# Ten late recurrent outputs move behind the next attention's queries, two at a time

## The chip, the cores and the metric

One core of one Trainium2 chip runs the whole program. The metric is the device time of one execution in microseconds; less is better. TensorE is PE, VectorE is DVE, ScalarE is ACT, GpSimd is POOL, SyncE is SP (it only issues DMAs here). Each engine works through its own instructions strictly in the order written, and stops at a semaphore wait until another engine has counted it up.

## The reference, cut to what matters

Two decoder layers over x of 2 x 1024 tokens with 256 channels (16 tiles of 128 tokens). Two of the six sublayers matter, both in layer 1. The first is a gated linear recurrence with quantised weights; its output is a normalised, quantised product with w_o. The second is a cross attention, 16 heads of width 16 over 154 context rows.

```python
h = ft * h + (1.0 - ft) * it                                   # scan over the tokens
o = _rmsnorm(o, g_norm_w) * g * jax.nn.sigmoid(g)
x = x + _bitlinear(o, w_o, nw_o)                               # "the outputs", one per tile
...
q = _split_heads(_layernorm(x) @ Wq + bq)                      # "the queries"
weights = softmax(q @ k / sqrt(16)); x = x + (weights @ v) @ Wo + bo
```

The scale of the quantised output needs the largest value of each token and the root of its sums.

## The kernel before, in words

`build` (L2871) runs the stages one after another; each stage is one block of five instruction streams, and a block ends on all engines before the next begins. The change touches two stages.

**The recurrent block** (`recurrent`, L1724) is one loop over steps k on every engine, 29 of them (`STEPS = NT + LAG`, L1730, with NT = 16 tiles and LAG = 13). Step k turns tile k+1 on PE, makes its products, and carries tile k-1 through the scan, k-2 through the way back, k-3 through maximum and sums. `out_scales` (L1981) runs on DVE after step 10 for tiles 0 to 7 and after step 18 for tiles 8 to 15. The output of tile o goes at step o + 13: POOL rounds it (L1803), PE transposes it (L1825), ACT evicts it (L1898), PE multiplies with w_o (L1831), DVE adds it to x (L2052) and takes the statistics of the next layer norm (`tile`, L128, which leaves the mean of a tile to the next call). So steps 16 to 28 hold no scan any more, only outputs.

The next attention hooks into the same steps (`nx` is a `CrossNarrow`, L3373): `pool_step`, `tensor_step`, `scalar_step` and `vector_step` are called at the end of each step. They split its weights in a high and a low part at steps 15 to 17 and make **pair 0** (tiles 0 and 1) at steps 18 to 24: root and reciprocal of the variance, normalisation on POOL (L3476), transposes (`turn_x`, L3524), high part on ACT (`high_x`), low part on DVE (`low_x`), twelve matmuls (`queries`, L3536), high and low part of the result (`high_q`, `low_q`). All of it passes through one PSUM bank, `Q_BANK` = 5. Then twelve DMAs lay the queries out in `qd` (`query_copies`, L3428), eight issued by SP and four by ACT.

**The attention block** (`run`, L3726) takes the other pairs 1 to 7 and all 16 tiles. Per tile: scores, maximum on DVE, exponential on ACT, a gather on POOL (L3781), turns on PE copied by ACT and DVE, the weighing (L3835), back, normalised, again, and output. PE, ACT and DVE follow an order that `order` (L3638) works out when the program is built: a list of items, each with an engine, an assumed duration and the items it needs; always the item that can start first goes next, with a small handicap for some kinds, and where several can start at once the one listed first. Scores of tile 2g need `laid` g, the copies of pair g; pair g's `high_q` goes behind the scores of tile 2g-3 (L3683), since `qd` has room for two pairs. SP issues the copies pair by pair, and after pair 1 the loads of the next stage.

## Time and profile before

| what | us |
| --- | --- |
| median of 3 runs (1425.46 to 1433.2) | 1432.91 |
| the profiled execution | 1432.4 |
| its span | 1430.7 |
| PE busy, of the span | 1296.7 (91%) |
| DVE busy | 1010.1 (71%) |
| ACT busy | 882.9 (62%) |
| POOL busy | 457.0 (32%) |
| recurrent block, first PE instruction | 808.19 |
| attention block, first DVE instruction | 917.14 |
| next block, first PE instruction | 1089.12 |
| a query copy, from issue to landing (median) | 2.0 |

The span is the program on the chip; the profiled execution's own time has 1.7 us around it. Views of the profile used here: the chain of waits that ended last; busy time by stretch; waits, which say whose instruction stood still and for whom; and the instructions of one engine in order of time, where a bracket gives the idle time before one and who ended it. The granted clock is PE's: 0.50 is 1.2 GHz, 1.00 is 2.4 GHz. Durations in the lists overlap by a tail that the next instruction does not wait for.

### The profile page before, as it was taken

To read this page: it belongs to the slowest core of one execution; us is meant where nothing else is said; L and a number is where in the kernel's file an instruction comes from. 1 tells how busy PE (TensorE), PEld (TensorE's weight loads), DVE (VectorE), ACT (ScalarE), POOL (GpSimd) and SP (SyncE) were. 2 spreads that over 40 slices of the span, in tenths; PEclk is the share of its full clock that TensorE was granted. 3 is DMA by queue.
4 is the path that set the end of the run, shared out by engine and by line. 5 is a ranking of instruction groups with operands and counts; after the bars stand their busy time and mean duration, and the time that the engine had idled before them with its cause. 6 is when DMAs were issued, how large, how long until landed. Compare 5 with 4: busy or idle time off the path is not lost. (4 is left out here: it accounts for less than half of the span.)

```text
span 1430.7 us, 27678 instructions
## 1 busy us (share of the span) xinstructions
PE 1296.7 (91%) x9691; PEld 1037.2 (72%) x9691; DVE 1010.1 (71%) x2014; ACT 882.9 (62%) x2215; POOL 457.0 (32%) x628
## 2 busy tenths in 40 slices
PE   4979999999699999989999866689988699999997
PEld 3534444436599999977888654578877699999995
DVE  4687878734566665556788687578875688888773
ACT  4427666774476666645121467478873688888883
POOL 5311222218444333326000356311100244444430
PEclk8979999999899999999999987599998799999998
DMA  4655422200000000003000210022203577777755
GB/s 91 189 122 138 68 46 47 47 1 5 30 2 2 1 2 1 2 6 121 1 0 1 75 24 1 23 62 47 51 10 107 187 232 232 232 233 233 230 158 188
DMA packets 97916, 116.15 MB, mean 81 GB/s; under 512 B 23549, under 2 KB 83187, under 8 KB 97779
## 3 DMA queue, kind: packets, MB, share of 16 engines
q1 hardware_dynamic: 88323, 99.83, 25.7%
q0 software_dynamic: 4416, 12.06, 2.6%
q10 hardware_dynamic: 5040, 2.49, 0.7%
q8 instruction: 78, 1.28, 0.4%
q14 instruction: 59, 0.48, 0.1%
HBM read 88.47 MB, written 16.55 MB: 73 GB/s over the span
## 5 line engine op out<-in xcount | busy, mean ns | idle before, releaser
L827 ACT ACTIVATE sa_probs<-ps 128x512 f32<-128x512 f32 (+1 forms) x304 | 154.5, 577 | 87.6 <-PE ps L780 86.4
L851 DVE TENSOR_REDUCE sa_top<-ps 128x2 f32<-128x1024 f32 (+3 forms) x160 | 171.8, 1114 | 40.9 <-PE ps L756 25.5
L2738 PE MATMUL ps<-me_h,me_w_parts 128*128 128x256 f32 x1104 | 140.9, 288 | 4.8 <-issue 2.9
L2738 PEld LDWEIGHTS ps<-me_h,me_w_parts 128*128 128x128 f32 x1104 | 137.3, 193 | 6.4 <-issue 3.1
L2752 PE MATMUL ps<-me_w_parts,me_mid 128*128 128x256 f32 x1104 | 136.3, 283 | 0.0
L2752 PEld LDWEIGHTS ps<-me_w_parts,me_mid 128*128 128x128 f32 x1104 | 132.4, 188 | 0.0
L3246 ACT ACTIVATE room<-ps,cx_top 128x154 f32<-128x154 f32 x256 | 96.6, 391 | 35.4 <-DVE cx_top L3295 34.9
L2819 DVE TENSOR_TENSOR me_w_parts<-me_chunk,me_w_parts 128x1024 fp32r<-128x1024 f32 x92 | 110.4, 1222 | 9.9 <-ACT me_w_parts L2779 8.3
L2803 ACT ACTIVATE me_full<-ps,me_b 128x256 f32<-128x256 f32 x184 | 95.2, 518 | 34.7 <-PE ps L2738 34.5
L2849 DVE TENSOR_TENSOR me_mid<-me_full,me_mid 128x256 fp32r<-128x256 f32 x184 | 89.9, 506 | 34.7 <-ACT me_mid L2805 34.6
L3125 POOL TENSOR_TENSOR room<-room 128x512 f32<-128x512 f32 x64 | 67.1, 1049 | 140.7 <-DVE room L3303 140.6
L753 PE MATMUL ps<-sa_k,sa_q 96*128 96x512 bf16 (+3 forms) x384 | 99.1, 342 | 4.8 <-DVE sa_top L851 3.3
L2697 POOL DMA_INDIRECT moe_results<-me_result,mp_target x46 | 53.0, 1151 | 155.5 <-DVE me_result L2837 149.1
L2779 ACT ACTIVATE me_w_parts<-me_chunk 128x1024 fp32r<-128x1024 f32 x92 | 100.1, 1148 | 0.0
L2805 ACT ACTIVATE me_mid<-ps,me_b 128x256 fp32r<-128x256 f32 x184 | 96.4, 524 | 0.0
L1498 PE MATMUL ps<-f_w_high,f_hid 128*128 128x512 f32 (+1 forms) x320 | 91.5, 371 | 2.0 <-DVE x L1660 2.0
L3295 DVE TENSOR_REDUCE cx_top<-ps 128x2 f32<-128x308 f32 x128 | 59.7, 470 | 46.7 <-PE ps L3165 46.0
L780 PE MATMUL ps<-sa_q,sa_k 99*128 99x512 bf16 (+3 forms) x384 | 89.4, 333 | 1.5 <-DMA sa_q<-sa_neg 0.9
L3910 ACT ACTIVATE cn_p<-ps,cn_top 128x154 f32<-128x154 f32 x256 | 79.1, 409 | 7.6 <-DVE cn_top L3964 7.4
L794 PE MATMUL ps<-sa_probs,v_all 128*32 128x512 f32 (+3 forms) x768 | 81.6, 498 | 1.8 <-ACT sa_o_raw L834 1.1
L753 PEld LDWEIGHTS ps<-sa_k,sa_q 96*128 96x128 bf16 x384 | 35.1, 100 | 62.8 <-DVE sa_top L851 32.5
L724 POOL TENSOR_SCALAR_AFFINE_SELECT sa_probs<-sa_probs 128x512 f32<-128x512 f32 x64 | 40.8, 637 | 103.2 <-ACT sa_probs L827 101.6
(466 smaller groups left out, 3370.5 us busy)
## 6 DMA issues: line engine op xcount, KB each, us to landing
me_chunk<-in_L_ffn_W_dram SPq DMA_DIRECT2D x92, 512.0 KB, 4.1
sa_k<-scr_k SPq DMA_DIRECT2D x48, 128.0 KB, 4.5
sa_q<-scr_q SPq DMA_DIRECT2D x96, 64.0 KB, 4.7
cn_qd<-cn_qh SPq DMA_DIRECT2D x60, 64.0 KB, 2.0
scr_q<-room SPq DMA_DIRECT2D x6, 512.0 KB, 5.6
scr_k<-room SPq DMA_DIRECT2D x6, 512.0 KB, 5.8
me_b<-in_L_ffn_b_dram SPq DMA_DIRECT2D x23, 128.0 KB, 3.6
x<-in_x_dram SPq DMA_DIRECT2D x4, 512.0 KB, 6.0
```

The lines of the kernel that those rows point to most:

```text
L753: last = pe.matmul(out[:, a:a + w], self.q_st[0:96, slot, half, h0 + j, q0:q0 + P], self.k_st[0:96, slot, h0 + j, k0:k0 + w], start=True, ...
L827: act.activation(probs[:, step % self.PROBS, h0:h0 + many, 0:w], src[:, :, 0:w], ACT.Exp, scale=DH ** -0.5).then_inc(exped.sem, 1)
L851: dve.tensor_reduce(top2[:, k % 2, k0 // 512, h0:h0 + many, sb % HBLK], src[:, :, 0:w], AX.X, ALU.max).then_inc(freed.sem, 1)
L1498: last = pe.matmul(ps[:, O_BANK + n % RING, 0:w], hid[:, g % 2, net, m, part, cols], wt[:, m, w0:w0 + w], start=(i == 0), stop=(i == len(t ...
L2738: last = pe.matmul(ps[:, MID + n % 4, 0:RT], w[:, u % 2, 0, i, DM * k + P * b:DM * k + P * b + P], h[:, u % 2, j, k, :], start=(m == 0), s ...
L2752: last = pe.matmul(ps[:, OUT + n % 2, 0:D], mid[:, u % 2, b, i, P * a:P * a + P], w[:, u % 2, 1, j, D * b:D * b + D], start=(m == 0), stop ...
L2779: act.activation(part(n, 0), chunk[:, n % BUF, :], ACT.Copy).then_inc(w_high.sem, 1)
L2803: act.activation(full[:, n % 4, :], ps[:, MID + n % 4, 0:RT], ACT.Relu, bias=col).then_inc(s_full.sem, 1)
L2805: act.activation(mid[:, u % 2, b, 0, :], ps[:, MID + n % 4, 0:RT], ACT.Relu, bias=col).then_inc(high.sem, 1)
L2819: dve.tensor_tensor(part(n, 1), chunk[:, n % BUF, :], raw(part(n, 0)), ALU.subtract).then_inc(w_low.sem, 1)
L2849: dve.tensor_tensor(mid[:, u % 2, b, 1, :], full[:, n % 4, :], raw(mid[:, u % 2, b, 0, :]), ALU.subtract).then_inc(low.sem, 1)
L3246: last = act.activation(p[:, h + i, :], ps[:, S_BANK + n % SR, M * i:M * i + M], ACT.Exp, bias=top[:, t % 2, h + i:h + i + 1], accum_out=d ...
```

## The change

The recurrent loop gets 19 steps with outputs (tiles 0 to 5) and three tail steps that only serve the attention. Pair 0 moves to steps 15 to 18 and pair 1 (tiles 2 and 3) is made at steps 18 to 21; their normalisation goes from POOL to DVE, at the beginning of a step. The weights are split at steps 2 to 4. `whole` takes statistics and mean of a tile at once.

The other ten outputs (tiles 6 to 15) go into the attention block, in five windows of two: window g holds tiles 2g+4 and 2g+5 and goes after `low_q` of pair g, in the same bank 5, and the turn of pair g+1 waits for its second add. POOL rounds a window's two outputs after the gather of an even tile. In place of ACT's root and DVE's reciprocal, the reciprocal root of the variance of two tiles is made by a chain of 17 small POOL instructions from a bit-shifted first guess, five times, after the gather of an odd tile (`o_rstd`). `order` gets items for all of it. Rounded rows, scales, w_o and a constant move into memory that outlives the recurrent block. The POOL constants of the next stage go from tile 3 to tile 11. In the cut below, lines that were only taken out are mostly left out (the listing above has them), and every engine's loop gets the longer range.

```diff
+    def whole(self, dve, t, final, n):
+        dve.wait_ge(final.sem, final.at(n))
+        if t >= 2:
+            dve.wait_ge(self.averaged.sem, self.averaged.at(t - 1))
+        dve.bn_stats(self.stats[:, t % 2, :], self.c.x[:, t, :]).then_inc(self.measured.sem, 1)
+        self.average(dve, t)
...
-    STEPS = NT + LAG
+    STEPS = NT + 3
+    EARLY = STEPS - LAG
...
+                pool.tensor_copy(nx.w_o[:, :, :], wt[:, 3, :, :]).then_inc(s["kept"].sem, 1)
+                pool.tensor_copy(nx.magic[:, :], magic[:, :]).then_inc(s["kept"].sem, 1)
+                for k in range(STEPS + nx.TAIL):
...
+                    if 0 <= k + 3 - LAG < EARLY:
...
+                    if k < STEPS:
+                        products(k)
...
+                    nx.vector_first(dve, k)
...
+                    if LAG <= k < STEPS:
...
+                            c.rowstat.whole(dve, o - 1, s["added"], o)
+                        if o == EARLY - 1:
+                            c.rowstat.whole(dve, o, s["added"], EARLY)
...
+    TAIL = 3
+    KEPT = NT - 10
+    WINDOWS = {g: range(2 * g + 4, 2 * g + 6) for g in range(1, 6)}
+    PARTS = tuple((t, t + 2) for t in range(6, NT, 2))
...
     def pool_step(self, pool, k):
...
-        if k == 15:
+        if k == 2:
...
             pool.tensor_scalar(self.wq[:, :, :], self.wq[:, :, :], DH ** -0.5, None, ALU.mult).then_inc(s["scaled"].sem, 1)
-        if k == 16:
+        if k == 3:
...
             pool.tensor_tensor(self.wol[:, :, :], self.wo[:, :, :], raw(self.woh[:, :, :]), ALU.subtract
...
-        if k == 17:
+        if k == 4:
...
             pool.tensor_tensor(self.wql[:, :, :], self.wq[:, :, :], raw(self.wqh[:, :, :]), ALU.subtract
...
-        if k in (19, 20):
...
-        if k == 19:
+        if k == 21:
...
-        if k == 21:
...
-        if k in (22, 23):
...
+        if k in (16, 19):
+            self.turn_x(pe, (k - 16) // 3)
+        if k in (17, 20):
+            for m in range(KD):
+                self.queries(pe, (k - 17) // 3, m)
     def turn_x(self, pe, g):
...
+        if g - 1 in self.WINDOWS:
+            self.wait(pe, "o_add", self.WINDOWS[g - 1][-1] + 1 - self.KEPT)
...
-        if k == 15:
+        if k == 2:
...
             act.activation(self.woh[:, :, :], self.wo[:, :, :], ACT.Copy).then_inc(s["o_high"].sem, 1)
-        if k == 16:
+        if k == 3:
...
             act.activation(self.wqh[:, :, :], self.wq[:, :, :], ACT.Copy).then_inc(s["q_high"].sem, 1)
+        if k in (15, 18):
+            a = slice(0, 2) if k == 15 else slice(2, 6)
+            self.wait(act, "shifted", 1 if k == 15 else 2)
+            act.activation(self.sd[:, a], self.ve[:, a], ACT.Sqrt).then_inc(s["rooted"].sem, 1)
+        if k in (16, 19):
+            self.high_x(act, (k - 16) // 3)
+        if k in (17, 20):
+            self.high_q(act, (k - 17) // 3)
...
-        if k == 21:
...
             self.query_copies(act, 0, 2)
...
     def vector_step(self, dve, k):
...
-        if k == 18:
...
-        if k == 19:
...
+        if k in (15, 18):
+            a = slice(0, 2) if k == 15 else slice(2, 6)
+            dve.wait_ge(self.c.rowstat.averaged.sem, self.c.rowstat.averaged.at(a.stop))
+            dve.tensor_scalar(self.ve[:, a], mv[:, a, 1], EPS, None, ALU.add).then_inc(s["shifted"].sem, 1)
+        if k in (16, 19):
+            self.low_x(dve, (k - 16) // 3)
+        if k in (17, 20):
+            self.low_q(dve, (k - 17) // 3)
+    def vector_first(self, dve, k):
+        if k in (16, 19):
+            i, a = (k - 16) // 3, slice(0, 2) if k == 16 else slice(2, 6)
+            self.wait(dve, "rooted", i + 1)
+            dve.reciprocal(self.rstd[:, a], self.sd[:, a]).then_inc(self.s["inverted"].sem, 1)
+            self.wait(dve, "inverted", i + 1)
+            self.normal(dve, a.start)
+            self.normal(dve, a.start + 1)
+    def normal(self, dve, t):
+        dve.tensor_scalar(self.xn[:, t % 4, :], self.c.x[:, t, :], self.c.rowstat.mv[:, t, 0:1], self.rstd[:, t:t + 1],
+                          ALU.subtract, ALU.mult).then_inc(self.s["xn"].sem, 1)
+    def o_round(self, pool, o):
+        pool.tensor_scalar(self.zo[:, o, :], self.zo[:, o, :], self.times_o[:, o:o + 1], ROUND, ALU.mult, ALU.add
+                           ).then_inc(self.s["o_round"].sem, 1)
+    def o_turn(self, pe, o):
+        n = o - self.KEPT
+        self.wait(pe, "o_round", n + 1)
+        for g, tiles in self.WINDOWS.items():
+            if o == tiles[0]:
+                self.wait(pe, "ql", g + 1)
+        if n:
+            self.wait(pe, "o_add", n)
+        for d in range(KD):
+            last = pe.transpose(self.c.ps[:, self.Q_BANK, P * d:P * d + P], self.zo[:, o, P * d:P * d + P], self.c.ident[:, :])
+        last.then_inc(self.s["o_turn"].sem, 1)
+    def o_evict(self, act, o):
+        n = o - self.KEPT
+        self.wait(act, "o_turn", n + 1)
+        act.activation(self.qt[:, :], self.c.ps[:, self.Q_BANK, 0:D], ACT.Identity, bias=self.magic[:, 1:2]
+                       ).then_inc(self.s["o_evict"].sem, 1)
+    def o_product(self, pe, o):
+        self.wait(pe, "o_evict", o - self.KEPT + 1)
+        for d in range(KD):
+            last = pe.matmul(self.c.ps[:, self.Q_BANK, D:2 * D], self.qt[:, P * d:P * d + P], self.w_o[:, d, :],
+                             start=(d == 0), stop=(d == KD - 1))
+        last.then_inc(self.s["o_product"].sem, 1)
+    def o_add(self, dve, o):
+        n, s, x = o - self.KEPT, self.s, self.c.x[:, o, :]
+        self.wait(dve, "o_product", n + 1)
+        dve.scalar_tensor_tensor(x, self.c.ps[:, self.Q_BANK, D:2 * D], self.unit_o[:, o:o + 1], x, ALU.mult, ALU.add
+                                 ).then_inc(s["o_add"].sem, 1)
+        self.wait(dve, "o_add", n + 1)
+        if n >= 2:
+            self.wait(dve, "o_mean", n - 1)
+        dve.bn_stats(self.o_stats[:, n % 2, :], x).then_inc(s["o_seen"].sem, 1)
+        self.wait(dve, "o_seen", n + 1)
+        dve.bn_aggr(self.c.rowstat.mv[:, o, :], self.o_stats[:, n % 2, :]).then_inc(s["o_mean"].sem, 1)
+    def o_var(self, dve, i):
+        a, s = slice(*self.PARTS[i]), self.s
+        self.wait(dve, "o_mean", self.PARTS[i][1] - self.KEPT)
+        dve.tensor_scalar(self.ve[:, a], self.c.rowstat.mv[:, a, 1], EPS, None, ALU.add).then_inc(s["o_var"].sem, 1)
+        self.wait(dve, "o_var", i + 1)
+        dve.tensor_scalar(self.half[:, a], self.ve[:, a].bitcast(I32), 1, None, ALU.arith_shift_right).then_inc(s["o_half"].sem, 1)
+    def o_rstd(self, pool, i):
+        a, s, link = slice(*self.PARTS[i]), self.s, self.o_link
+        v, y, w = self.ve[:, a], self.guess[:, a], self.work[:, a]
+        def then(instruction):
+            instruction.then_inc(link.sem, 1)
+            pool.wait_ge(link.sem, link.next())
+        self.wait(pool, "o_half", i + 1)
+        then(pool.tensor_scalar(y.bitcast(I32), self.half[:, a], -1.0, float(0x5f3759df), ALU.mult, ALU.add))
+        for n in range(4):
+            then(pool.tensor_tensor(w, y, y, ALU.mult))
+            then(pool.tensor_tensor(w, w, v, ALU.mult))
+            then(pool.tensor_scalar(w, w, -0.5, 1.5, ALU.mult, ALU.add))
+            if n < 3:
+                then(pool.tensor_tensor(y, y, w, ALU.mult))
+        pool.tensor_tensor(self.rstd[:, a], y, w, ALU.mult).then_inc(s["inverted"].sem, 1)
...
-            add(("gather", t, 0), "POOL", 1.0, [("exp", t, ns - 1)] + ([("turn", t - 2, 4)] if t >= 2 else []))
+            if t == 0:
+                for o in self.WINDOWS[1]:
+                    add(("o_round", o, 0), "POOL", 0.46, [])
+            add(("gather", t, 0), "POOL", 1.0, [("exp", t, ns - 1)] + ([("turn", t - 2, 4)] if t >= 2 else [])
+                + ([("o_round", self.WINDOWS[1][-1], 0)] if t == 0 else [])
+                + ([("o_round", self.WINDOWS[t // 2 + 2][-1], 0)] if t % 2 and t // 2 + 2 in self.WINDOWS else [])
+                + ([("o_rstd", t // 2 - 1, 0)] if t % 2 == 0 and 0 < t // 2 <= len(self.PARTS) else []))
+            if t % 2 == 0:
+                for o in self.WINDOWS.get(t // 2 + 2, ()):
+                    add(("o_round", o, 0), "POOL", 0.46, [("gather", t, 0)])
+            elif t // 2 < len(self.PARTS):
+                add(("o_rstd", t // 2, 0), "POOL", 4.7, [("gather", t, 0), ("o_var", t // 2, 0)])
...
-        for g in range(1, NPAIR):
-            add(("turn_x", g, 0), "PE", 0.42, [("normal", t, 0) for t in (2 * g, 2 * g + 1) if t >= 4]
...
+                add(("normal", t, 0), "DVE", 0.36, ([("turn_x", t // 2 - 2, 0)] if t >= 8 else [])
+                    + [("o_rstd", i, 0) for i, part in enumerate(self.PARTS) if part[0] <= t < part[1]])
+        def window(g, before):
+            for o in self.WINDOWS.get(g, ()):
+                add(("o_turn", o, 0), "PE", 0.24, [("o_round", o, 0)] + before
+                    + ([("o_add", o - 1, 0)] if o > self.KEPT else []))
+                add(("o_evict", o, 0), "ACT", 0.38, [("o_turn", o, 0)])
+                add(("o_product", o, 0), "PE", 0.24, [("o_evict", o, 0)])
+                add(("o_add", o, 0), "DVE", 0.85, [("o_product", o, 0)])
+                for i, part in enumerate(self.PARTS):
+                    if o == part[1] - 1:
+                        add(("o_var", i, 0), "DVE", 0.3, [("o_add", o, 0)])
+        add(("laid", 1, 0), "SP", 8.0, [])
+        window(1, [])
+        for g in range(2, NPAIR):
+            add(("turn_x", g, 0), "PE", 0.42, [("normal", t, 0) for t in (2 * g, 2 * g + 1)]
+                + ([("low_q", g - 1, 0)] if g > 2 else [])
+                + ([("o_add", self.WINDOWS[g - 1][-1], 0)] if g - 1 in self.WINDOWS else []))
...
+            window(g, [("low_q", g, 0)])
...
+                self.o_link = Chain(self.s["o_root"])
...
+                for o in self.WINDOWS[1]:
+                    self.o_round(pool, o)
...
+                    if t % 2 == 0:
+                        for o in self.WINDOWS.get(t // 2 + 2, ()):
+                            self.o_round(pool, o)
+                    elif t // 2 < len(self.PARTS):
+                        self.o_rstd(pool, t // 2)
+                    if t == 11:
...
+                        for i, part in enumerate(self.PARTS):
+                            if t == part[0]:
+                                self.wait(dve, "inverted", i + 3)
+                        dve.wait_ge(s_x.sem, s_x.at((t - 4) // PAIR + 1))
+                        self.normal(dve, t)
```

## Rows read from the trace of the kernel before

**Rows 1.** Busy us by stretch (length; PE, PEld, DVE, ACT, POOL; granted clock; DMA)

```profile
894.00:906.00 12.00, 9.10 (x34) 6.24 (x35) 6.01 (x27) 3.86 (x9) 8.85 (x13) 0.50 0.01 2
922.00:928.00 6.00, 5.92 (x26) 5.64 (x27) 3.50 (x6) 5.07 (x17) 1.22 (x2) 0.50 0.00 0
970.30:987.70 17.40, 16.36 (x182) 15.12 (x180) 15.25 (x36) 14.58 (x44) 2.44 (x4) 1.00 0.22 49
```

**Rows 2.** Waits, 896 to 917.2: who waited for whom, total us, times, longest

```profile
DVE x L2052 <- PE ps L1831: 9.5, 8, 2.6
```

**Rows 3.** Instructions in order of time (start, duration, idle before), DVE, tail

```profile
889.28 0.85 DVE L2035 TENSOR_TENSOR_SCAN room<-hg_forget_t,room,ps 128x128 f32<-128x128 f32 x2 [0.99 <-ACT hg_forget_t L1933]
...
894.15 0.22 DVE L1986 TENSOR_SCALAR hg_floor<-hg_sum_h 128x8 f32<-128x8 f32 x1
...
896.21 0.16 DVE L3616 TENSOR_SCALAR cn_ve<-x_mv 128x4 f32<-128x4 f32 x1
...
917.14 0.94 DVE L3996 TENSOR_SCALAR cn_ve<-x_mv 128x12 f32<-128x12 f32 x1 [0.32 <-PEq L1766]
```

**Rows 4.** The same view, ACT and PE, recurrent block's tail

```profile
893.42 1.28 ACT L1947 ACT_TABLE_LOAD   x1
...
894.34 1.91 PE L3516 MATMUL ps<-cn_wo,cn_cols 128*128 128x256 f32 x4
...
899.83 1.12 PE L3532 MATMUL ps<-ident,cn_xn 128*128 128x128 f32 x4 [0.42 <-POOL cn_xn L3476]
...
907.18 0.84 ACT L3608 ACTIVATE cn_qh<-ps,cn_bq 128x256 fp32r<-128x256 f32 x2 [1.23 <-PE ps L3544]
...
908.05 2.81 ACTq L3433 DMA_DIRECT2D cn_qd<-cn_qh  x4
```

**Rows 5.** The same view, ACT and PE, the attention block's head

```profile
920.81 3.42 ACT L3910 ACTIVATE cn_p<-ps,cn_top 128x154 f32<-128x154 f32 x11
...
925.64 0.50 PE L3544 MATMUL ps<-cn_xh,cn_wqh 128*128 128x256 f32 x1
...
928.07 0.41 PE L3544 MATMUL ps<-cn_xh,cn_wql 128*128 128x256 f32 x1
...
940.89 1.08 PE L3835 MATMUL ps<-cn_pt,cn_vm 128*32 128x128 f32 x32
...
953.02 1.08 PE L3835 MATMUL ps<-cn_pt,cn_vm 128*32 128x128 f32 x32
```

**Rows 6.** The same view, PE, ACT and SP's queue, pairs 4 and 5

```profile
965.90 0.60 PE L3532 MATMUL ps<-ident,cn_xn 128*128 128x128 f32 x4
...
971.41 0.60 ACT L3597 ACTIVATE cn_xh<-ps 128x512 fp32r<-128x512 f32 x1
...
983.25 0.60 PE L3532 MATMUL ps<-ident,cn_xn 128*128 128x128 f32 x4
...
983.82 2.52 SPq L3433 DMA_DIRECT2D cn_qd<-cn_ql  x4
...
991.35 0.46 PE L3801 MATMUL ps<-cn_kd,cn_qd 96*128 96x308 f32 x2
```

**Rows 7.** The same view, DVE and PE, one recurrent output beside pair 0

```profile
908.03 0.48 DVE L2052 SCALAR_TENSOR_TENSOR x<-ps,hg_unit_o,x 128x256 f32<-128x256 f32 x1 [1.24 <-PE ps L1831]
...
908.85 0.84 DVE L3634 SCALAR_TENSOR_TENSOR cn_ql<-ps,cn_bq,cn_qh 128x256 fp32r<-128x256 f32 x2
...
908.71 0.38 PE L1831 MATMUL ps<-hg_wt,hg_qt 128*128 128x256 bf16 x2
```

**Rows 8.** Line 1803 alone: durations in ns, least, median, most

```profile
L1803 POOL TENSOR_SCALAR hg_zo<-hg_zo,hg_times_o x16: 469/482/1174, 865.8 to 904.4; 128x256 f32<-128x256 f32 x16
```

**Rows 9.** Instructions by line, POOL: count, busy us, mean ns, idle before

```profile
L717 POOL TENSOR_TENSOR sa_parts<-sa_top_rest,sa_parts 128x16 bf16<-128x16 f32 x16 | 3.5, 218 | 1.3
```

**Rows 10.** Instructions in order of time, POOL, recurrent block

```profile
829.97 0.41 POOL L1791 TENSOR_SCALAR room<-room 128x256 f32<-128x256 f32 x1 [1.06 <-ACT room L1921]
...
885.46 1.49 POOL L3464 TENSOR_SCALAR cn_wq<-cn_wq 128x512 f32<-128x512 f32 x1
```

More of the change, by code:

```diff
@@ L141, in average, with done @@
         dve.bn_aggr(self.mv[:, t, :], self.stats[:, t % 2, :]).then_inc(self.averaged.sem, 1)
[L143 to L145 removed]
+    def done(self, tiles=NT):
+        self.measured.passed(tiles)
+        self.averaged.passed(tiles)
 class LayerNorm:
@@ L1872, in _ @@
                 nx.tensor_keys(pe)
-                for k in range(STEPS):
+                for k in range(STEPS + nx.TAIL):
                     if k + 1 < STEPS:
@@ L1905, in _ @@
                 nx.scalar_values(act)
-                for k in range(STEPS):
+                for k in range(STEPS + nx.TAIL):
                     if 0 <= k - 2 < NT:
@@ L2008, in _ @@
                 at(dve, "scale", 1)
-                for k in range(STEPS):
+                for k in range(STEPS + nx.TAIL):
+                    nx.vector_first(dve, k)
                     if k in ROW_STEPS:
```

74 lines of the change are left out of this document (22 added, 52 removed).

## The prediction

> **What bounds the kernel now.** I read the views in this order: the page's chain of waits, the busy time by stretch, the waits of the recurrent block's tail, then the instructions of both blocks in order of time. The chain is followed back from the last instruction and ends inside the experts' stage, which the change leaves alone; the change can only move the moment at which that stage starts. So I argue from the two stretches that the change touches.
>
> The recurrent block's tail is bound by latency. From 894 to 906 us PE, DVE and ACT are busy 9.1, 6.0 and 3.9 of 12 us, and PE is granted 0.50, its 1.2 GHz level [rows 1]. The wait that costs most there is DVE's for an output's product, 9.5 us over 8 outputs [rows 2]: one output after another goes PE, ACT, PE, DVE, and pair 0's transposes and queries stand between them in the same in-order queues.
>
> The attention block is the opposite. In 970.3 to 987.7 us PE is busy 16.4 of 17.4 us at 1.00 (2.4 GHz), DVE 15.3, ACT 14.6, POOL 2.4 [rows 1]. One pair of tiles takes 17.35 us, from the turn of pair 4 at 965.90 to that of pair 5 at 983.25 [rows 6]. PE is the limit, DVE is close behind it, POOL is free.
>
> Its head is poor: the second tile's weighing is at 940.89, the third's at 953.02, 12.1 us later instead of 8.7 (half of 17.35), because tiles 2 and 3 need pair 1's queries, which are made at 925.64 [rows 5] and then still have to be copied.
>
> **Part 1, the recurrent block.** Steps 19 to 28 carried ten outputs and pair 0; now there are tail steps 19 to 21 with pair 1 alone. I follow the path to the block's end, which is 0.32 us before the next block's first DVE instruction at 917.14, so at 916.8 [rows 3].
>
> - Step 16: reciprocal and two normalisations (about 1.1 us, estimated from the 0.48 us of an output's add [rows 7]) now stand ahead of DVE's work. 0.99 us of idle time before the scan at 889.28 [rows 3] takes most of it, but they first wait for a square root that ACT can start only after DVE's step 15. I take the scan 0.9 late, 890.2. The 1.28 us table load of that root [rows 4] starts before its wait is over and lies beside DVE's add and statistics; step 18 needs none then. If that cover is gone, it costs up to 1.3.
> - Steps 16 and 17: after scan, add and statistics (2.0, estimate) DVE waits for pair 0: low part 0.7, twelve query matmuls 2.8 (925.64 to the last at 928.07 with its 0.41 [rows 5]), high part 0.84 [rows 4], low part 0.84 [rows 7]. That is 897.4. Behind the waiting low part on DVE stand the last maximum, output 5 and three statistics, 2.1, so the output scales start at 899.5, against 894.15 before [rows 3]: 5.3 late, though the step count has fallen.
> - The scales take 2.06 (894.15 to 896.21 [rows 3]): 901.5. Variance, root, reciprocal and two normalisations 1.4: 902.9. Turn 1.12 [rows 4]: 904.1. ACT is by then issuing four copies for 2.81 us [rows 4], until 904.7. High 0.6, low 0.7, queries 2.8, high 0.84, low 0.84: 910.5. The bias product (1.91 [rows 4]) runs on PE beside the last two and ends about 0.2 later.
>
> With the same handover the next block starts at 911.1, against 917.14: **6 us won**. Bounds: 3, if DVE's wait for pair 0 and the late root each cost 1.5 more, and 9, if the dense queries at step 17 bring the clock up for pair 1.
>
> Edits at nothing: the weight preparation at steps 2 to 4 (1.49 us on POOL for the first [rows 10], smaller ones after it, two ACT copies) lies in POOL's wait of about 1.1 us a step [rows 10] and in front of a gate product that nobody needs for two steps; without that cover, 1 us. The copy of the output weights precedes the first forget gate, and POOL idles there. The constants go from tile 3 to tile 11, on the idle POOL.
>
> **Part 2, the attention's head.** The first exponential is at 920.81 [rows 5], 3.7 us after the start, behind root, pair 1's high part and a table load. Root and high part are gone: 2 won. Pair 1's matmuls, 2.8 us [rows 5] on a PE that is busy 5.9 of 6 us there [rows 1], are gone. The gap before the third weighing, 12.1 less 8.7, closes by up to 3.4, since SP can issue pair 1's twelve copies at the start. All together 8.2, but they overlap: work that PE did in the gap is done anyway, and PE still starts at 1.2 GHz. I take 5; bounds 2 and 8.
>
> **Part 3, ten outputs and five variances inside the attention.** An output costs PE two matmuls, 0.38 us with their tail [rows 7], and two transposes; in a full queue, where tails overlap, I count 0.25 for each couple (estimate, two thirds): 0.5. ACT has one eviction of about 0.4 (half of the 0.84 high part, which is two of that size [rows 4]) and is not the limit. DVE has add, statistics and mean, 0.82 between the starts 908.03 and 908.85 [rows 7]. Two outputs a pair make PE 16.4 + 1.0 = 17.4, ACT 15.5, DVE 15.3 + 1.6 + 0.4 (two small ones) = 17.3. On PE alone four windows in the full stretch (the first lies in the head) cost 4 x 1.0 = 4.0. With PE and DVE both near 17.4 the idle 1.0 that PE has today will not shrink; the period becomes 18.4 to 18.8. I take **5 lost**; bounds 3 (windows fill PE's idle time) and 10.
>
> POOL: ten roundings of 0.48 [rows 8] and five chains of 17 small dependent instructions, each 0.22 + 1.3/16 = 0.30 [rows 9], so 5.1 a chain. A chain stands after tile t's gather and ahead of tile t+1's; with bias add and gather (1.3, estimate) it stays under the 8.7 of a tile, so nobody waits: cost 0. If the output behind it is late, the next gather waits, and with it PE's turn of the rest.
>
> One rounding of the 16 took 1.17 us against a median of 0.48 [rows 8], beside a DVE instruction. The Trainium skill, page "SBUF — State Buffer", section "Who interferes with whom", says that GpSimd and VectorE hold a shared port pair exclusively, so one of them blocks for the other's whole instruction. That row fits. By that rule the 12 normalisations on DVE could each wait for one POOL instruction whenever POOL is busy, which with the chains is nearly half of the time: 12 x 0.5 x 0.3 = 1.8 us as an estimate, and the sum below would end 2 us higher, at 1429, inside the forecast's band.
>
> **Sum.** Against the profiled execution, 1432.4: -6 -5 +5 = -6, so 1426.4; the median of the runs, 1432.91, lies 0.5 above that execution, so **1427**. That is -0.4%. A measurement of this kernel tells about 1% from no change, 14.3 us: faster is below 1418.6, slower above 1447.2.
>
> **Rivals.**
> - *The head gives everything.* All bounds on the good side: -9 -8 +3 = -14, 1419; 3 more, if the period stays at 17.4 because the windows fill PE's idle 1.0, brings 1416. For: until 928 DVE is busy 3.5 of 6 us and PE is at 1.2 GHz [rows 1], so a denser head has room. Against: DVE at 17.3 of 18.4. Chance 0.2.
> - *The gain is eaten.* The period goes to 19.5, DVE being the second bound: 4 x 2.1 = 8.5 and the head gives 2: -6 -2 +8.5, 1433. Chance 0.2.
> - *The query bank's loop gets too long: slower.* Place: bank 5, through which the pair's turn, high, low, queries, high, low go, then two outputs of four hops each, then the next pair's turn. Today six hops fill the whole 17.35 with about 5 us of work, so a hop waits some 2 us for its engine. Eight more hops at that wait are 16 + 4 us of work. The copies of pair 4 end their issue at 986.34 and its scores follow at 991.35 [rows 6], 3 us after they land (2.0 us to landing, the page's DMA issues). It decides once a window takes more than about 8 us: the 3 of slack and the 5 by which the turn of 965.90 waits for its high part at 971.41 [rows 6]. At 14 us a window, 4 x 6 = 24 late: 1432.9 - 11 + 24 = 1446, and 1452 at 16. Against it: when scores wait, engines empty and hops shorten. Chance 0.12.
> - *The change moves the wait only.* Low clock stays longer in the head, since the dense queries before the rise are gone: 4 us more at half speed, 2 lost; inside the forecast.
>
> The forecast itself (1420 to 1432) has 0.48.
>
> **Numbers.** Faster by over 1%: most of the first rival, 0.18. Slower: the part of the third above 1447, 0.12 with what I have not thought of. Same: 0.70. The range 1416 to 1441 takes in the first two rivals and the near part of the third.
>
> **What would show it.** Right: the attention block's first DVE instruction at 910 to 912; output scales about 5 us later than now; pair 1's copies issued at that block's start; no wait of scores on a DMA; a pair period of 18.4 to 18.8 while windows run, 17.35 after. Wrong: a block start after 914 or before 908 (part 1), a period under 18 or over 19.2 (part 3), scores that wait on copies (third rival), gathers late behind a POOL chain.

## The result, and the profile after

The changed kernel takes 1458.14 us, the median of four runs (1455.23 to 1459.17), against 1433.06 for the kernel before beside it: ratio 1.0184, 95% interval 1.016 to 1.0207: **slower**, by 1.6 to 2.1%. The profiled execution is the one of 1455.23, with a span of 1453.5 against 1430.7.

Cut at the same instructions as in the table of before (first PE instruction of the recurrent block, first DVE instruction of the attention block, first PE instruction of the next block), the 22.8 us lie here:

| stretch | before | after | difference |
| --- | --- | --- | --- |
| up to the recurrent block (not touched) | 808.19 | 803.29 | -4.9 |
| recurrent block | 108.95 | 101.53 | -7.4 |
| attention block | 171.98 | 204.43 | +32.4 |
| the rest (not touched) | 341.6 | 344.3 | +2.7 |

The first and last row are what two executions differ by: over all the runs below the first stretch takes 803 to 811 us and the last 341.6 to 344.5, whichever kernel it is. The recurrent block gained 7.4 us, and the attention block lost over four times as much.

**The recurrent block.** The kernel after, PE and then DVE, instructions in order of time (start, duration, idle time before):

```profile
803.29 0.85 PE L1831 MATMUL ps<-ident,room 128*128 128x128 f32 x6 [2.05 <-PEq L1411]
...
884.74 0.84 DVE L2049 TENSOR_TENSOR_SCAN room<-hg_forget_t,room,ps 128x128 f32<-128x128 f32 x2
...
893.59 0.17 DVE L1999 TENSOR_SCALAR hg_floor<-hg_sum_h 128x8 f32<-128x8 f32 x1
...
895.50 0.16 DVE L3639 TENSOR_SCALAR cn_ve<-x_mv 128x4 f32<-128x4 f32 x1
...
904.82 0.42 DVE L4130 TENSOR_TENSOR cn_bb<-ps,cn_bb 128x256 f32<-128x256 f32 x1 [0.32 <-PEq L1776]
```

These answer to [rows 3]. The block starts 4.9 us earlier here, so with 4.9 added the last scan is at 889.6 (before 889.28), the output scales start at 898.5 (before 894.15, 4.3 late) and the attention block at 909.7 (before 917.14).

**The head.** The same view of the kernel after, ACT and then PE, against [rows 5]:

```profile
907.00 0.47 ACT L3678 ACTIVATE cn_qt<-ps,cn_magic 128x256 bf16<-128x256 f32 x1 [3.41 <-PE ps L3672]
907.49 1.28 ACT L4049 ACT_TABLE_LOAD   x1
908.79 2.35 ACT L4049 ACTIVATE cn_p<-ps,cn_top 128x154 f32<-128x154 f32 x8
...
918.90 1.08 PE L3970 MATMUL ps<-cn_pt,cn_vm 128*32 128x128 f32 x32
...
927.20 1.08 PE L3970 MATMUL ps<-cn_pt,cn_vm 128*32 128x128 f32 x32
...
936.10 1.08 PE L3970 MATMUL ps<-cn_pt,cn_vm 128*32 128x128 f32 x32 [0.71 <-DVE cn_pt L4103]
...
945.01 1.08 PE L3970 MATMUL ps<-cn_pt,cn_vm 128*32 128x128 f32 x32 [0.49 <-DVE cn_pt L4103]
```

The first exponential stands 4.0 us after the block's start instead of 3.7. Root and high part are gone from in front of it, but the eviction of window 1's first output (L3678) now stands there, after 3.4 us in which ACT waited for its turn on PE; with the hops left out, in run 1 below, it is 2.0 us. The weighings come 8.3, 8.9 and 8.9 us apart; the gap of 12.1 before the third is gone.

**The loop of the query bank.** Then it breaks. SP's queue in the kernel after, the first eight copies of pairs 1 to 6:

```profile
904.77 5.82 SPq L3456 DMA_DIRECT2D cn_qd<-cn_qh  x8
...
927.52 5.09 SPq L3456 DMA_DIRECT2D cn_qd<-cn_qh  x8
...
953.31 5.06 SPq L3456 DMA_DIRECT2D cn_qd<-cn_qh  x8
...
983.09 5.08 SPq L3456 DMA_DIRECT2D cn_qd<-cn_qh  x8
...
1012.70 5.07 SPq L3456 DMA_DIRECT2D cn_qd<-cn_qh  x8
...
1041.65 5.19 SPq L3456 DMA_DIRECT2D cn_qd<-cn_qh  x8
```

From pair 2 on the pairs come 25.8, 29.8, 29.6 and 29.0 us apart, where [rows 6] have 17.35. What fills the third of these four loops is seen between the copies of pair 4 (983.09) and pair 5 (1012.70). PE, and then all of ACT's instructions until the pair's split into a high part (L3619):

```profile
992.55 0.76 PE L3936 MATMUL ps<-cn_kd,cn_qd 96*128 96x308 f32 x2 [0.98 <-DMA cn_qd<-cn_ql]
...
994.52 1.09 PE L3553 MATMUL ps<-ident,cn_xn 128*128 128x128 f32 x4
...
994.02 0.95 ACT L4049 ACTIVATE cn_p<-ps,cn_top 128x154 f32<-128x154 f32 x3 [3.40 <-DVE cn_top L4097]
995.61 2.35 ACT L4049 ACTIVATE cn_p<-ps,cn_top 128x154 f32<-128x154 f32 x8 [0.64 <-DVE cn_top L4097]
998.16 0.95 ACT L4049 ACTIVATE cn_p<-ps,cn_top 128x154 f32<-128x154 f32 x3 [0.21 <-DVE cn_top L4097]
999.45 0.60 ACT L4055 ACTIVATE cn_pt<-ps 128x512 f32<-128x512 f32 x1 [0.34 <-PE ps L3952]
999.94 1.51 ACT L4049 ACTIVATE cn_p<-ps,cn_top 128x154 f32<-128x154 f32 x5
1002.01 0.60 ACT L4055 ACTIVATE cn_pt<-ps 128x512 f32<-128x512 f32 x1 [0.56 <-PE ps L3952]
1002.51 3.98 ACT L4049 ACTIVATE cn_p<-ps,cn_top 128x154 f32<-128x154 f32 x13
1006.76 0.60 ACT L4059 ACTIVATE cn_oraw<-ps 128x512 f32<-128x512 f32 x1 [0.27 <-PE ps L3973]
1007.63 0.60 ACT L4055 ACTIVATE cn_pt<-ps 128x512 f32<-128x512 f32 x1 [0.28 <-PE ps L3952]
1008.12 0.59 ACT L3619 ACTIVATE cn_xh<-ps 128x512 fp32r<-128x512 f32 x1
```

The scores wait 0.98 us for the copies of pair 4 and then start both of its tiles; window 4 ends at 994.4, and pair 5's turn follows at 994.52. The bank is ready about 995.6. But the split starts at 1008.12: ahead of it in ACT's queue stand 32 exponentials (3 + 8 + 3 + 5 + 13, all sixteen heads of tiles 8 and 9), three evictions and the raw rows of tile 8. Before, turn and split of pair 4 lay 5.5 us apart, start to start [rows 6]; now it is 13.6 us here and again in the next loop, and until the split is done nothing else of the bank can move.

The first two loops are long by other steps. In the second the split comes 6.1 us after its turn, and the steps behind it wait too. In the first it follows its turn at once, but the window itself ends late, with its second addition (L3691); DVE, PE and ACT:

```profile
943.13 0.47 DVE L3691 SCALAR_TENSOR_TENSOR x<-ps,cn_unit_o,x 128x256 f32<-128x256 f32 x1
...
943.92 0.60 PE L3553 MATMUL ps<-ident,cn_xn 128*128 128x128 f32 x4
...
944.56 0.60 ACT L3619 ACTIVATE cn_xh<-ps 128x512 fp32r<-128x512 f32 x1
```

Two rows of the waits of the kernel after, 905 to 1090, and one of the kernel before, 917 to 1090 (us in total, times, longest):

```profile
POOL cn_guess L3716 <- DVE cn_half L3705: 42.2, 4, 17.8
...
PE ps L3936 <- DMA cn_qd<-cn_ql: 7.4, 4, 2.5
...
PE ps L3801 <- DMA cn_qd<-cn_ql: 0.3, 1, 0.3
```

PE's waits for copies, 7.4 us against 0.3, say that the tiles have run out of queries. GpSimd waits for windows, with the next tile's gather behind it. POOL at 990 to 1003:

```profile
995.95 0.19 POOL L3716 TENSOR_SCALAR cn_guess<-cn_half 128x2 int32<-128x2 int32 x1 [13.88 <-DVE cn_half L3705]
...
1000.36 0.19 POOL L3723 TENSOR_TENSOR cn_rstd<-cn_guess,cn_work 128x2 f32<-128x2 f32 x1
1000.51 0.73 POOL L3907 TENSOR_TENSOR x<-x,cn_bb 128x256 f32<-128x256 f32 x1
1001.18 0.53 POOL L3911 COPY cn_rest<-cn_p 128x416 f32<-128x416 f32 x1
1001.67 0.72 POOL L3907 TENSOR_TENSOR x<-x,cn_bb 128x256 f32<-128x256 f32 x1
```

A chain of 17 takes 4.6 us (995.95 to 1000.55; the prediction had 5.1), and the gather at 1001.18 comes after it. Last, busy time by stretch (columns as in [rows 1]): the head's 17.2 us, four loops from pair 2's copies to pair 6's, and the loop just read:

```profile
918.90:936.10 17.20, 16.42 (x180) 14.88 (x181) 14.56 (x33) 14.99 (x45) 6.66 (x23) 1.00 0.19 46
927.50:1041.60 114.10, 96.51 (x916) 83.68 (x910) 83.34 (x197) 73.55 (x212) 31.14 (x108) 0.91 0.12 29
983.00:1012.70 29.70, 25.33 (x210) 21.41 (x214) 19.25 (x47) 16.30 (x47) 5.67 (x21) 0.83 0.11 28
```

In the head PE is busy 95% of the time at 1.00; over the four loops 85% at a granted clock of 0.91, and 0.83 in the one read above.

### The profile page after: what moved, and what is told of

It is laid out like the page before. It is cut to its first block and busy times, and to the rows that moved or that the text cites. A ratio compares the mean times of both kernels' runs of the same rounds, so it can differ in the third digit from the quotient of the medians.

```text
span 1453.5 us, 27757 instructions
## 1 busy us (share of the span) xinstructions
PE 1304.5 (90%) x9691; PEld 1046.5 (72%) x9691; DVE 1018.0 (70%) x2028; ACT 882.9 (61%) x2215; POOL 470.8 (32%) x711
## 5 line engine op out<-in xcount | busy, mean ns | idle before, releaser
L762 PE MATMUL ps<-sa_k,sa_q 96*128 96x512 bf16 (+3 forms) x384 | 96.5, 335 | 5.7 <-DVE sa_top L860 4.2
L2819 ACT ACTIVATE me_mid<-ps,me_b 128x256 fp32r<-128x256 f32 x184 | 96.5, 524 | 0.0
```

The source lines that it names most:

```text
L762: last = pe.matmul(out[:, a:a + w], self.q_st[0:96, slot, half, h0 + j, q0:q0 + P], self.k_st[0:96, slot, h0 + j, k0:k0 + w], start=True, ...
L2819: act.activation(mid[:, u % 2, b, 0, :], ps[:, MID + n % 4, 0:RT], ACT.Relu, bias=col).then_inc(high.sem, 1)
```

## Experiments

Theory A: the bank's loop is too long by the windows' eight hops (the prediction's third rival). Theory B: GpSimd's chain behind a late window holds up the next gather. Theory C: the written order. `order` adds a pair's and a window's items after those of the tiles and gives the pair's steps handicaps, one line of the kernel:

```python
held = {"queries": 0.3, "high_q": 0.3, "high_x": 0.45, "low_x": 0.15, "raw": -0.3}
```

so that a split which is ready together with a tile's exponential goes behind it, each time. Ratios are to the runs of the kernel before in the same comparison (their median lies between 1428.2 and 1433.06, so runs of different comparisons are set beside each other by ratio); "attention" is from DVE's bias addition to its gate logits in the profiled execution; "copies" is the mean distance of the pairs' copies, pairs 2 to 6.

| run | median us | ratio, 95% interval | attention us | copies us |
| --- | --- | --- | --- | --- |
| before | 1433.06 | | 171.3 | 17.2 |
| after | 1458.14 | 1.0184 (1.016 to 1.0207) | 203.8 | 28.5 |
| 1: hops left out, order kept | 1454.69 | 1.0182 (1.0152 to 1.0212) | 201.4 | 28.2 |
| 2: chain cut, order kept | 1455.63 | 1.0194 (1.0163 to 1.0226) | 201.0 | 27.7 |
| 3: weights | 1422.29 | 0.995 (0.9929 to 0.9971) | 168.7 | 20.7 |
| 4: two outputs at once | 1435.87 | 1.0046 (1.0028 to 1.0063) | 182.1 | 23.6 |
| 5: one weight | 1436.23 | 1.0055 (1.0033 to 1.0076) | 182.2 | 24.5 |
| 6: before, weights | 1422.12 | 0.9954 (0.9936 to 0.9972) | 162.2 | 16.7 |
| 7: head alone | 1428.55 | 1.0 (0.998 to 1.002) | 167.1 | 17.1 |
| 8: head alone, weights | 1418.82 | 0.9939 (0.9915 to 0.9962) | 157.2 | 16.6 |
| 9: two at once, weights | 1421.17 | 0.9944 (0.9926 to 0.9961) | 167.9 | 18.4 |
| 10: 3 without hops | 1425.15 | 0.9974 (0.9956 to 0.9992) | 169.9 | 21.4 |
| 11: 3 without additions | 1419.77 | 0.9924 (0.9899 to 0.9948) | 168.2 | 20.4 |

**Run 1: the hops left out, the order kept.**

```diff
-                    elif what == "o_turn":
-                        self.o_turn(pe, t)
-                    elif what == "o_product":
-                        self.o_product(pe, t)
+                    elif what in ("o_turn", "o_product"):
+                        pass
...
-        self.wait(dve, "o_product", n + 1)
-        dve.scalar_tensor_tensor(x, self.c.ps[:, self.Q_BANK, D:2 * D], ...
+        self.wait(dve, "o_round", n + 1)
+        dve.scalar_tensor_tensor(x, self.zo[:, o, :], ...
```

> Left out of the changed kernel: the turn, the eviction and the product of each of the ten late outputs (the addition takes the rounded rows instead, so its length on DVE stays); every other instruction stands in the written order of the changed kernel. Theory A (the query bank's loop is too long by its eight more hops): the copies of the pairs come some 18 to 20 us apart instead of 29.5, so five windows give back about 9 us each of 32 and the kernel runs in about 1420 us, 38 below the changed one. Theory B (GpSimd's chain for the ten late scales, which stands ahead of the next tile's gather and waits for the window): the window ends early, the wait of 42 us in four goes, 1420 to 1430 us too. Theory C (the order in which the engines' instructions are written, in which the bank's steps stand behind those of the tiles): the steps that are left still wait behind the tiles' work, the copies stay 24 us or more apart, and the kernel runs in 1440 to 1452 us.

The copies stay 28.2 us apart and nothing is won. Turn and split of pair 5 in this run, PE and ACT, instructions in order of time:

```profile
996.34 1.09 PE L3553 MATMUL ps<-ident,cn_xn 128*128 128x128 f32 x4 [0.41 <-DVE x L3694]
...
1009.95 0.59 ACT L3619 ACTIVATE cn_xh<-ps 128x512 fp32r<-128x512 f32 x1
```

13.6 us again between turn and split. GpSimd's wait for windows in the same run (us, times, longest):

```profile
POOL cn_guess L3719 <- DVE cn_half L3708: 41.5, 4, 18.7
```

It is as long as before too. The written order makes the loop of 28 us without the hops; they are not needed to explain it. But the order was planned with the hops in it, so this run alone doesn't clear them; run 3 does. That order alone loses more than theory C had expected.

**Run 2: GpSimd's chain cut to its first instruction, the order kept.**

```diff
-        then(pool.tensor_scalar(y.bitcast(I32), self.half[:, a], -1.0, float(0x5f3759df), ALU.mult, ALU.add))
-        for n in range(4):
...
+        pool.tensor_scalar(self.rstd[:, a].bitcast(I32), self.half[:, a], -1.0, float(0x5f3759df), ALU.mult, ALU.add
+                           ).then_inc(s["inverted"].sem, 1)
```

> Left out: the sixteen Newton instructions of each of GpSimd's five chains (the first guess is the scale); nothing else moves, the wait for the window included. A chain is 17 x 0.275 = 4.6 us in the trace of the changed kernel. Theory B (the chain stands between a late window and the next tile's gather, so that the tile's last turn and all behind it come later): 4.3 us less in each of four windows, so 17 us, 1441 us. Theories A and C: the chain has most of a loop's time, 0 to 5 us less, 1453 to 1458 us.

GpSimd's wait for windows in this run (us, times, longest):

```profile
POOL cn_rstd L3716 <- DVE cn_half L3705: 41.1, 4, 17.8
```

Five chains of 4.6 became five instructions, and the time did not move beyond its interval; the wait for windows is the same 41 us. GpSimd waits, but what it holds up is late for another reason: in the kernel after, the view of the gathered tile names 0.2 us in all that an engine waited for a gather. Theory B falls.

**Run 3: other weights, nothing else.** The weights are those, of the sets that a search went through, for which the planner's own plan ends earliest.

```diff
-        held = {"queries": 0.3, "high_q": 0.3, "high_x": 0.45, "low_x": 0.15, "raw": -0.3}
+        held = {"queries": 0.15, "high_q": -0.45, "high_x": 0.45, "low_x": -0.3, "raw": -0.3, "exp": 0.45, "o_rstd": 0.3,
+                "weigh": 0.15, "normal": -0.3, "turn_x": -0.15, "low_q": 0.3, "gather": 0.15, "o_evict": 0.3}
```

> The same instructions as the changed kernel; only the weights by which the planner picks among the steps that could start are others (the bank's steps are no longer put back by 0.3 to 0.45, the exponentials and the weighing are), so the written order of PE, DVE and ACT differs around the windows. Theory A (the loop of sixteen hops is too long whatever the order): the copies of the pairs stay 27 us or more apart, 1450 to 1458 us. Theory B: the gathers still stand behind the chains, so most of the 42 us of waits stay, above 1445 us. Theory C (the order): the pairs' copies come 20 to 22 us apart, the attention block falls from 204 to 172 to 180 us, and the kernel runs in 1425 to 1435 us.

As theory C expected, and somewhat better; theory A falls with it: all hops are there, and the copies come 18.5 to 25.5 us apart, 20.7 on average. (The expectation says that no step of the bank is put back any more. The split still is, by 0.45, but the exponentials now are by as much.) The same instructions, 2.3 points of the ratio less (1.0184 to 0.995, some 33 us), and 0.5% faster than the kernel before. GpSimd's wait for windows in this run:

```profile
POOL cn_guess L3716 <- DVE cn_half L3705: 4.4, 1, 4.4
```

Busy time in it, from pair 3's copies to pair 6's:

```profile
944.60:1008.40 63.80, 59.66 (x624) 53.24 (x616) 58.01 (x141) 51.73 (x153) 23.57 (x86) 1.00 0.16 39
```

42.2 us of GpSimd's waiting have become 4.4 without a change to its queue, and PE is busy 94% at 1.00.

**Run 4: both outputs of a window through the bank together**, weights unchanged, planned anew.

```diff
-                add(("o_turn", o, 0), "PE", 0.24, [("o_round", o, 0)] + before ...
-                add(("o_evict", o, 0), "ACT", 0.38, [("o_turn", o, 0)])
-                add(("o_product", o, 0), "PE", 0.24, [("o_evict", o, 0)])
+                add(("o_turn", g, 0), "PE", 0.45, [("o_round", self.WINDOWS[g][-1], 0)] + before)
+                add(("o_evict", g, 0), "ACT", 0.6, [("o_turn", g, 0)])
+                add(("o_product", g, 0), "PE", 0.45, [("o_evict", g, 0)])
```

> Both outputs of a window go through the bank together: four transposes, one eviction of 512 columns, four products, two additions, so four hops a window are left where there were eight; weights of the planner as in the changed kernel, the order planned anew. Theory A: four hops of some 1.4 us less in each loop, the copies some 23 us apart, about 25 us less in all, 1433 us. Theory C: the hops are not the cost, but the order changes with them; between 1440 and 1455 us. Theory B: the window ends some 4 us earlier, and GpSimd's waits shrink by as much, 1440 us.

The time is near theory A's, but runs 1 and 3 speak against it; with fewer hops the planner wrote another order, in which the splits start 2.7 to 5.2 us after their turns. Alone this run would have misled.

**Run 5: one weight.**

```diff
-        held = {"queries": 0.3, "high_q": 0.3, "high_x": 0.45, "low_x": 0.15, "raw": -0.3}
+        held = {"queries": 0.3, "high_q": 0.3, "high_x": -0.6, "low_x": 0.15, "raw": -0.3}
```

> The changed kernel with one weight of the planner changed: the split of a pair's turned rows on ACT (the step after PE's turn of the pair) is put ahead by 0.6 instead of back by 0.45; the order is planned anew. In the trace of the changed kernel this split starts 13.6 us after the turn's end in two of the loops, behind 32 exponentials of the two tiles that the pair's copies have just released. Theory C (the written order): the split starts within 3 us of the turn, the loops go from 29.5 to some 24 us, about 13 us less in all, 1445 us; what is left above the kernel before is the order of the other bank steps. Theory A: the time goes to another hop of the same loop, 1455 to 1460 us.

Turn and split of pair 6 in this run, PE and ACT, instructions in order of time:

```profile
1012.10 0.63 PE L3553 MATMUL ps<-ident,cn_xn 128*128 128x128 f32 x4
...
1012.76 0.60 ACT L3619 ACTIVATE cn_xh<-ps 128x512 fp32r<-128x512 f32 x1 [0.22 <-PE ps L3553]
```

The four loops' busy time in the same run, from pair 2's copies to pair 6's:

```profile
923.70:1021.50 97.80, 84.19 (x869) 73.69 (x867) 82.49 (x197) 71.78 (x212) 31.61 (x111) 1.00 0.14 34
```

The split follows 0.7 us after its turn, and 1.3 points of the ratio are won (1.0184 to 1.0055, some 18 us; 21.6 in the profiles' attention block), more than the 13 us expected. Part of the surplus may be the clock: against the four loops of the kernel after, DVE and ACT have the same instructions (x197, x212) and nearly the same busy time, while PE is busy 84.2 us for 869 instructions at 1.00 instead of 96.5 us for 916 at 0.91, so 97 ns each instead of 105. How much of that lay on the path isn't separated. Nor did one weight move one step only: the planner wrote all three queues anew.

**The two parts of a loop.** Cut at the end of a pair's last step on DVE (`low_q`) and at the end of its window's second addition, each of the four loops falls into the window and the six steps of the next pair, waits included. Before, there was no window, and the steps took 17.35 us [rows 6].

| run | windows, us | mean | next pair's steps, us | mean |
| --- | --- | --- | --- | --- |
| after | 15.3, 9.3, 10.2, 9.8 | 11.2 | 12.2, 19.0, 19.2, 19.2 | 17.4 |
| 1: hops left out | 15.4, 8.1, 9.9, 10.7 | 11.0 | 12.2, 18.0, 19.2, 19.2 | 17.1 |
| 3: weights | 8.1, 9.4, 12.8, 12.0 | 10.6 | 12.5, 10.2, 11.8, 9.4 | 11.0 |
| 5: one weight | 14.4, 14.6, 10.4, 11.0 | 12.6 | 12.2, 12.2, 14.3, 11.6 | 12.6 |

In the kernel after, the windows are simply added: the pair's steps keep the length that they had without windows. A window is about as long without its hops (run 1) and in a good order (run 3), so what sets its length is where its two additions stand in DVE's queue. What other weights shorten is the pair's own steps.

**Runs 6 to 8: the control, and the change without its late outputs.**

```diff
+        held = {"queries": 0.15, "high_q": 0.6, "high_x": 0.45, "low_x": -0.6, "raw": -0.6, "gather": -0.15, "weigh": 0.15,
+                "exp": 0.45, "low_q": -0.3, "normal": 0.15}
```

> Control: the kernel before, nothing but its planner's weights changed (the exponentials and the weighing put back, the split of low rows ahead). If the weights give in any kernel what they gave behind the change, it runs in 1418 to 1422 us, and the change is worth nothing once both orders are set; if the weights of the kernel before already suit its order, 1426 to 1430 us, and the change is worth the 6 us by which the re-weighted changed kernel beat it.

```diff
-    STEPS = NT + 3
-    EARLY = STEPS - LAG
+    STEPS = NT + LAG
+    EARLY = NT
...
-    WINDOWS = {g: range(2 * g + 4, 2 * g + 6) for g in range(1, 6)}
+    WINDOWS = {}
```

> The change without its late outputs: all sixteen outputs in the recurrent block's own steps as before, the pairs 0 and 1 and the weights' parts made inside them, the planner's weights as before. The prediction's head term alone: the first exponential some 4 us after the block's start instead of 3.7 and no wait for pair 1 at tiles 1 and 2, 5 us less in the attention block, the recurrent block as before or up to 2 us longer: 1422 to 1426 us. Rival: the two pairs lengthen the recurrent steps by what they save, 1427 to 1430 us.

```diff
+        held = {"queries": 0.6, "high_q": -0.15, "high_x": -0.6, "low_x": 0.15, "raw": -0.45, "exp": 0.3, "gather": 0.3,
+                "low_q": 0.6, "normal": 0.6, "turn_x": 0.3, "weigh": 0.15}
```

> The kernel of the run above with the planner's weights chosen for it. If the written order is what the rest of the time hangs on: another 6 to 10 us less, 1414 to 1418 us, the fastest so far. Rival: with a loop of 18 us the order has slack, 1421 to 1426 us.

The control gains 0.46% from weights alone and ties with run 3 (ratios 0.9954 and 0.995): with the orders that were found for both, the whole change is worth nothing. In the profiles run 3's recurrent block is 8.4 us shorter than the control's (99.8 against 108.1) and its attention block 6.5 us longer. The head alone is 4.2 us shorter in the attention block in the profile (171.3 to 167.1), with a recurrent block as long as before (108.7). Its time doesn't show this: it is the 1427 to 1430 us of the rival, 0.6 below the kernel before by the medians, and the ratio's interval of 0.2% to either side leaves no room for 4.2 us. Why profile and times differ is open. With weights the head is 5.0 us shorter in the attention block (162.2 to 157.2) and 3.3 by the medians, with intervals that overlap. Run 8, the head without late outputs, lies 0.8 us above the range that it was expected in, but has the lowest ratio of the kernels that do all the work, 0.61% below the kernel before; its interval overlaps with those of runs 3, 6 and 9.

**Runs 9 to 11: what the windows cost in a good order.** Runs 3 and 8 leave 11.5 us (168.7 against 157.2). Run 9 is run 4 with weights of its own, runs 10 and 11 are run 3 with the hops (as in run 1) or DVE's work left out:

```diff
-        dve.scalar_tensor_tensor(x, self.c.ps[:, self.Q_BANK, D:2 * D], self.unit_o[:, o:o + 1], x, ...
-        dve.bn_stats(self.o_stats[:, n % 2, :], x) ...
-        dve.bn_aggr(self.c.rowstat.mv[:, o, :], self.o_stats[:, n % 2, :]) ...
+        dve.tensor_copy(self.o_seen[:, o:o + 1], self.c.ps[:, self.Q_BANK, D:D + 1]).then_inc(s["o_add"].sem, 1)
```

> Both outputs of a window through the bank together, and the planner's weights chosen for that. In the profiles of the re-weighted kernels the five windows still cost 11.5 us in the attention block (168.7 us with them, 157.2 us without). If what is left is the hops in the bank's loop (theory A in small): half of it goes, 1415 to 1418 us. If it is the load of PE and DVE, which are busy 94 and 89 hundredths of these loops: 1420 to 1424 us, as the re-weighted kernel with eight hops.

> The order of the re-weighted changed kernel, instruction for instruction, with the turns, evictions and products of the ten late outputs left out (the additions take the rounded rows instead), as in the first run with the old order. Theory C with the load behind it: 5 windows x 2 x (0.4 + 0.5 + 0.4) us of PE and ACT work go, at most 8 us where they lie on the path: 1415 to 1420 us. Theory A: without the hops the loop falls to 18 us, some 11 us less, 1410 to 1412 us.

> The order of the re-weighted changed kernel with its hops as they were, and DVE's work on the late outputs left out: the addition (476 ns), the statistics (427 ns) and their mean (182 ns) of each of ten tiles give way to one copy of a single column. If DVE's load is what the windows still cost (10 x some 1.07 us by the starts of these rows, against 11.5 us to explain), 8 to 10 us less than the re-weighted kernel, 1412 to 1415 us. If it is the order's own remainder (whoever waits, waits as before), 1419 to 1423 us.

None gets at it: 167.9, 169.9 and 168.2 us of attention against 168.7. Run 9's time is what it expected of load. Run 10 missed both of its ranges and is no faster than run 3. Run 11's time is what it expected of the order's remainder: its ratio is 0.26 points below run 3's, with intervals that overlap, where about 0.6 points were expected if DVE's work were the cost. Leaving work out of a queue whose order stays is no measure of the work when its neighbours wait for others. Busy time in run 8, four loops from pair 2's copies to pair 6's, to be read beside run 3's row:

```profile
937.60:1004.10 66.50, 64.54 (x721) 60.03 (x720) 59.60 (x136) 59.08 (x173) 9.79 (x16) 1.00 0.20 49
```

PE is busy 97% there and 94% in run 3, at the same clock, so little of PE is left for the windows' work. The same view over the whole attention block, run 3 and then run 8:

```profile
908.90:1077.60 168.70, 154.89 (x1561) 137.26 (x1561) 137.38 (x333) 127.49 (x365) 43.69 (x139) 0.96 0.15 36
914.80:1072.00 157.20, 149.14 (x1521) 137.03 (x1521) 125.07 (x296) 125.53 (x356) 22.45 (x44) 0.92 0.16 39
```

Of the 11.5 us PE is busy 5.8 and idle 5.7 (at mean clocks of 0.96 and 0.92). DVE is busy 12.3 us more, but when run 11 took 8.9 us of that out, the block stayed as long. So PE's load accounts for about half of what the windows still cost; whether another order would win back the idle half is open.

## Why the prediction was wrong

- **Part 1** was right: -7.4 us where it said -6 (bounds -3 and -9). Output scales 4.3 late where it said 5.3; block start 909.7, with the offset, where it said 911.1.
- **Part 2** agrees in the profiles: -4.2 and -5.0 in the attention block of runs 7 and 8 where it said -5, copies of pair 1 issued at 904.77, the block's start, and 3.2 of the 3.4 us of the gap before the third weighing gone. The times of run 7 don't show it. Its first term failed in the changed kernel: the 2 us of root and high part went to the eviction of window 1, which the prediction had not put into the head.
- **Part 3 failed**, in the step "the period becomes 18.4 to 18.8"; it became 25.8 to 29.8. The step added busy time per engine to a full loop, as if the order of the queues would fit itself to the new work. The loads were sized well enough: by the busy time of runs 3 and 8 an output costs PE about 0.6 us where 0.5 was said, and DVE about 1.2 with its share of the variance where 1.0 was said. But the windows cost 36.7 us (203.8 against 167.1 in run 7) where 5 was said. The order is written by a rule that puts the bank's steps behind an exponential that is ready at the same time; before, the bank had some 5 us to spare in each loop, which the prediction itself read from [rows 6], and that time was not given up. In two of the four loops the window moves the next pair's turn to the moment at which the copies of the pair before it land and release 32 exponentials, and the split goes behind them all; in the first the window itself ends late, in the second several steps wait a little each.
- **The third rival** named the right place and the right sign (scores waiting for copies, 7.4 us in PE's row). Its size, 24 us, was near by luck: it took 14 us a window, where the kernel after has 11.2 on average, and by its own rule, 4 x (11.2 - 8), that costs 13 of the 36.7 us. (By that rule 16 us a window give 1454, not 1452.) The rest is the pair's own steps, which it expected to shrink by the 8 us to spare and which stayed at 17.4. In run 3 they did shrink, to 11.0, and there the rule comes out, 4 x (10.6 - 8) = 10 against 11.5. Its reason for a window's length, eight hops that each wait for an engine, fell with runs 1 and 3: the loop has its 28 us without them, and 20.7 with them in another order. Its counter-argument, "when scores wait, engines empty and hops shorten", didn't help here: in the loop read above the split stood inside a burst of exponentials.
- **GpSimd at cost 0**: by run 2 the chain's length is worth nothing in this order, and by run 3 the waits of 42 us went with the order, without a change to GpSimd's queue. The step was right, but not for its reason, that nobody waits.
- **The shared port** is a small term. Five of the 12 normalisations on DVE in the attention block took 0.51 to 0.72 us, each beside GpSimd's memset, bias addition or gather; together the 12 took 1.25 us more than at the median before, 402 ns. That fits the lock on the port pair that the Trainium skill's page "SBUF — State Buffer", section "Who interferes with whom", states, and the estimate of 1.8 us, though not its reason, the chains: none of the 12 runs beside a chain, whose result they wait for. Whether any of it lay on the path isn't shown.
- **The chance** of 0.12 for slower was too small: a rival whose turning point (a window of 8 us) had been worked out needed the trace's evidence on how the order places new steps, and that evidence was there, the 5.5 us between turn and split.

The normalisations' line in the kernel after, durations in ns (least, median, most), and one of the five, which starts while the bias addition of 1001.67 runs:

```profile
L3656 DVE TENSOR_SCALAR cn_xn<-x,x_mv,cn_rstd x16: 395/409/721, 883.4 to 1031.8; 128x256 f32<-128x256 f32 x16
...
1001.84 0.71 DVE L3656 TENSOR_SCALAR cn_xn<-x,x_mv,cn_rstd 128x256 f32<-128x256 f32 x1
```

## What to carry to other kernels

When new steps go into queues whose order a planner writes, cost the order, not only the load: look at what the planner's handicaps and ties do to a step that becomes ready in a burst, and re-set its weights with the change. Then give the kernel before the same treatment, or a gain of the weights is booked to the change. And an experiment that leaves instructions out of a fixed order measures the order; what it shows has to be backed, as here by run 3, by one that keeps the instructions and changes the order.

## What the runs showed of the hardware

PE's granted clock fell to its lower level, 1.2 GHz, several times in the attention block of the kernel after: the mean is 0.91 over the four loops and 0.83 in the one read above, where the four transposes of a turn take 1.09 us (994.52) instead of 0.60 [rows 6]. It fell there as the scores ended a wait for copies (0.98 us, at 992.55); in the 12.5 us before that PE was busy 9.2. So late copies cost, in this kernel, the wait and longer matmuls as well; the prediction had the low clock in the head only. But such a wait doesn't always bring the clock down. In run 5 PE waited for copies too, once for 2.88 us, and its four loops ran at 1.00:

```profile
985.09 0.48 PE L3936 MATMUL ps<-cn_kd,cn_qd 96*128 96x308 f32 x2 [2.88 <-DMA cn_qd<-cn_ql]
```

What decides between the two cases isn't shown.
